# Sixteen units of one batch in place of eight units of two: slots for inputs, stacks and values, and a new step table

## The chip, the cores and the metric

The kernel runs on one core of one Trainium2 chip. A core has TensorE (PE) for matrix products, VectorE (DVE), ScalarE (ACT) and GpSimd (POOL) for elementwise work, and SyncE (SP), which here issues every DMA. The metric is the device time of one launch in microseconds, lower is better. The profile is of one execution. Its times count from the first instruction, and "PEclk" in it is TensorE's granted clock: 1.00 is the upper of its two levels (2.4 GHz), 0.50 the lower (1.2 GHz).

## What is computed

Four cross-attention blocks one after the other, on 16 batches of 128 tokens with 256 features. `ctx` is the same context in all four. Everything is float32, and no batch needs anything of another.

```python
def reference(x, ctx, mask0, mask1, ...):
    # block 0 ("a", then its MLP "b"): 16 heads of 16, keys and values from [ctx; x]
    q, (k, v) = x @ q_w + q_b, heads(concat([ctx, x]) @ kv_w + kv_b)
    o = softmax(where(mask0, q k^T / 16, -inf)) v @ out_w + out_b + x
    x1 = gelu(rmsnorm(o, w) @ mlp_w1 + b1) @ mlp_w2 + b2 + x
    # block 1 ("c"): 32 query heads of 8 over 8 key heads
    x2 = layernorm(softmax(q k^T / sqrt(8) + mask1) v @ Wo + bo + x1)
    # block 2 ("d"): one head of 16 over the 256 feature columns
    x3 = softmax(q k^T) applied to (Wv ctx + bv), + x2
    # block 3 (also "d"): one head of 256
    return x3 + alpha * softmax(q k^T / 16) (ctx w_v) w_o
```

## The kernel before

**Units and rounds.** A unit is two batches (`J = 2`, `T = 256` tokens); there are eight. The work of a unit is cut into named steps, and a hand-written table `ROUND` says in which order one round runs them: each row has a lag, and in round r the step works on unit r - lag. With lags 0 (LOAD) to 4 (FOURTH) up to four units are under way at once, block 0 of one beside the MLP of another, block 1 of a third and blocks 2 and 3 of a fourth. `PLAN` is the table written out for all rounds. Every engine runs its own part of the plan strictly in that order, so a step's place in the table sets what stands in front of it on each of the engines and in SP's queue.

**Banks.** Each stream (a, b, c, d) owns two PSUM banks of 128x512 and fills them in turn. `wait_bank` makes TensorE wait until the bank's reader is done; `made` and `read` are the counters of both sides.

**What follows what, inside a unit.** `a_project` projects queries and keys (L396). ScalarE evicts each twice (L731, L737: float32 and its bfloat16 rounding), and GpSimd and VectorE split the float32 rest into two more bfloat16 pieces (L1128, L887, L1133). `a_gather` on SP writes the pieces to DRAM (`q0d`, `k0d`, L337 and L340) and reads them back as stacks with one head's channels on the partitions (`q0s`, `k0s`, L343 and L346). `a_scores` (L444) multiplies them in 16 pair tiles per unit, and VectorE takes their maxima (L921). `a_split` and `a_maxima` put the maxima into the stack by one more small DMA; `a_weights` (L463) multiplies again in the other orientation with the maximum taken off, and ScalarE applies exp (L753). `a_attend`, `a_turn`, `a_join`, `a_out` end the block; `a_norm` is its rms norm. `b_norm`, `b_up` (L396, gelu L783), `b_down` (L521), `b_add` are the MLP. Then `b_turn`, `b_project` and `b_stack` make block 1's stacks in the same manner (`q1d`, `q1s`), `c_scores` (L555) with maxima by L983 and L985, `c_weights` (L572, VectorE L1009, exp L803), `c_attend` (L584), `c_turn`, `c_join`, `c_out`, `c_norm`. The steps that begin with d are blocks 2 and 3, and `d_output` issues the store of the result.

**One copy of everything.** Inputs, stacks, values and masks have one buffer each, for two batches. So `a_load` waits for the last reader of the unit before, and `a_gather` waits for its last `a_weights`. Several tiles lie on top of one another in the memory of the two weight tiles `p0` and `p1` (`q0f`, `k0f`, `up`, `p2`, `p3`, `q1f`, `x3_t`), with waits that keep their uses apart.

**The tail of the chain on SP.** For a unit the loads of the stacks are issued as

```python
sp.wait_ge(s_k0, 3 * u + 3)
sp.dma_start(k0d.rearrange("p (t c) h q -> (c h) p t q", t=KT), k0p[:]).then_inc(s_k0_gather, 16)
sp.wait_ge(s_k0_gather, 16 * (u + 1))
for of, to, n in ((0, 3, 3), (1, 1, 2), (2, 0, 1)):
    sp.dma_start(k0s[...], rows(k0d, of, n)).then_inc(s_k0_stack, 16)
```

Of the kernel before, what the change touches and what calls it, by code (L numbers as in the profile page):

```python
# [37 lines left out]
A_Q, A_K, A_V, A_S, A_M, A_ST, A_PV, A_OT, A_FT, A_OUT, A_NEXT = 0, 1, 3, 5, 21, 22, 30, 31, 42, 43, 10  # L40
# [6 lines left out]
ROUND = [
    (THIRD, "c_scores", 1, 3), (FIRST, "a_project", 0), (FIRST, "a_project", 1), (SECOND, "b_norm"),
    (FIRST, "a_project", 2), (FOURTH, "d_text"), (THIRD, "c_split"), (SECOND, "b_up", 0), (SECOND, "b_up", 1),
    (THIRD, "c_maxima"), (FOURTH, "d_output"), (FIRST, "a_stack"), (SECOND, "b_up", 2), (SECOND, "b_up", 3),  # L50
    (FIRST, "start"), (THIRD, "c_weights", 0, 0), (SECOND, "b_down", 0), (THIRD, "c_weights", 0, 1),
    (SECOND, "b_down", 1), (THIRD, "c_weights", 0, 2), (SECOND, "b_down", 2), (THIRD, "c_weights", 0, 3),
    (SECOND, "b_down", 3), (SECOND, "b_add"), (THIRD, "c_attend", 0), (THIRD, "c_weights", 1, 0),
    (THIRD, "c_weights", 1, 1), (FIRST, "a_gather"), (SECOND, "b_turn"), (THIRD, "c_weights", 1, 2),
    (FIRST, "a_scores", 0, 0), (THIRD, "c_weights", 1, 3), (SECOND, "b_project"), (FIRST, "a_scores", 0, 1),
    (THIRD, "c_turn", 0), (FIRST, "a_scores", 0, 2), (THIRD, "c_attend", 1), (SECOND, "b_keep"), (THIRD, "d_load"),
    (SECOND, "b_load"), (FIRST, "a_scores", 0, 3), (THIRD, "d_context", 0), (THIRD, "c_turn", 1),
    (FIRST, "a_scores", 1, 0), (THIRD, "d_context", 1), (SECOND, "b_stack"), (THIRD, "c_join"),
    (FIRST, "a_scores", 1, 1), (THIRD, "c_out", 0), (FIRST, "a_scores", 1, 2), (THIRD, "c_out", 1),
    (THIRD, "d_context_keys"), (THIRD, "c_norm", 0), (THIRD, "c_norm", 1), (FIRST, "a_scores", 1, 3),  # L60
    (THIRD, "c_norm", 2), (FIRST, "a_split"), (THIRD, "d_context_values"), (FIRST, "a_values", 0), (THIRD, "d_query"),
    (FIRST, "b_residual"), (FIRST, "a_maxima"), (FIRST, "b_keys"), (THIRD, "d_scores"), (FIRST, "a_values", 1),
    (SECOND, "c_scores", 0, 0), (FIRST, "a_weights", 0, 0), (FIRST, "a_weights", 0, 1), (THIRD, "d_scale", 0),
    (SECOND, "c_scores", 0, 1), (FIRST, "a_weights", 0, 2), (FIRST, "a_weights", 0, 3), (SECOND, "c_scores", 0, 2),
    (THIRD, "d_scale", 1), (THIRD, "d_turn", 0), (FIRST, "a_attend", 0), (SECOND, "c_scores", 0, 3),
    (FIRST, "a_weights", 1, 0), (FIRST, "a_weights", 1, 1), (THIRD, "d_turn", 1), (SECOND, "c_residual"),
    (SECOND, "c_scores", 1, 0), (FIRST, "a_weights", 1, 2), (THIRD, "d_attend"), (FIRST, "a_weights", 1, 3),
    (SECOND, "c_scores", 1, 1), (FIRST, "a_turn", 0), (FIRST, "a_residual"), (FIRST, "a_attend", 1),
    (FIRST, "a_turn", 1), (THIRD, "d_x"), (LOAD, "a_load"), (SECOND, "c_scores", 1, 2), (FIRST, "a_join"),
    (THIRD, "d_text_scores"), (FIRST, "a_out"), (FIRST, "a_norm"),  # L70
# [1167 lines left out]
```

## Time and profile before

| | us |
|---|---|
| median of 3 runs (818.1 to 828.07) | 821.08 |
| the profiled execution | 815.04 |
| its span, first to last instruction | 813.2 |
| TensorE busy | 652.7 (80%) |
| VectorE busy | 467.4 (57%) |
| ScalarE busy | 341.5 (42%) |
| GpSimd busy | 135.5 (17%) |
| DMA, share of the 16 engines' span | 33% |
| mean granted clock | 0.887 |

A matmul's end in the profile is modelled, and neighbours overlap in it: the pace of a stream of matmuls is read from the starts of two groups, not from the mean duration of one. A float32 matmul appears as two records, each with its own weight load, and a bfloat16 matmul or a transpose as one. A round is read between the first query projections of two units (`bank_a<-h_t,wq`).

### The profile page before, as it was taken

Reading aid. Unit: us, or ns where it says so; the run is one execution under the profiler, and the core shown is the slowest. Engines: PE = TensorE matmul, PEld = TensorE weight load, DVE = VectorE, ACT = ScalarE, POOL = GpSimd, SP = SyncE. Lnnn points to the kernel's source line nnn. Section 1 sums busy time; section 2 is a strip of 40 time slices with the busy share of each in tenths; the row PEclk is TensorE's granted clock in tenths of the full one; section 3 lists DMA queues with packets and bytes.
Section 4 is the critical chain, followed back from the end, with each engine's and each line's share of the span. In section 5 each row is a group of like instructions: output and inputs, shape, how many; then the busy total and the mean of one; then the engine's idle time right before and its main releaser. Section 6 shows DMA issues by size and latency. Waiting matters only on the chain.

```text
span 813.2 us, 12761 instructions
## 1 busy us (share of the span) xinstructions
PE 652.7 (80%) x4592; PEld 454.3 (56%) x4592; DVE 467.4 (57%) x1922; ACT 341.5 (42%) x701; POOL 135.5 (17%) x109
## 2 busy tenths in 40 slices
PE   3277856898989798997899798979897987976685
PEld 2235643665577566764687466745674666654243
DVE  3050216545966577656766587658764876456552
ACT  2104500555255625553346326652655253641242
POOL 4300303030401121121203040304021210020000
PEclk9757978699989989998889899989999899995587
DMA  9801175008420824072503641183209220130100
GB/s 283 207 13 42 41 149 117 25 27 178 102 53 2 197 67 107 2 178 52 141 2 94 124 115 41 37 181 91 65 7 210 64 53 1 42 97 17 42 0 14
DMA packets 46158, 66.67 MB, mean 82 GB/s; under 512 B 3976, under 2 KB 37776, under 8 KB 43728
## 3 DMA queue, kind: packets, MB, share of 16 engines
q1 hardware_dynamic: 46096, 65.86, 33.2%
q8 instruction: 37, 0.61, 0.3%
q14 instruction: 25, 0.20, 0.1%
HBM read 49.14 MB, written 15.99 MB: 80 GB/s over the span
## 4 chain that ended last, share of the span: by engine, by line
PE 54%; issue 15%; DVE 11%; DMA 10%; ACT 7%; SPq 2%; POOL 2%; POOLq 0%; DVEq 0%; ACTq 0%
PE bank_b L396 10%; PE bank_a L396 9%; PE bank_b L521 7%; DMA q1s<-q1d 6%; DVE m L921 5%; PE bank_a L473 4%; PE bank_c L555 4%; ACT p L753 3%; PE bank_c L584 3%; PE bank_a L463 3%; PE bank_c L572 2%; PE bank_a L444 2%; DVE p L1009 2%; PE bank_d L669 2%; DMA q1d<-q1p 1%
## 5 line engine op out<-in xcount | busy, mean ns | idle before, releaser
L985 DVE CUSTOM_DVE_ANT_0 masked<-bank_c,m_l 128x128 f32<-128x128 f32 x512 | 113.3, 286 | 21.4 <-issue 21.1
L921 DVE TENSOR_REDUCE m<-bank_a 128x2 f32<-128x512 f32 x128 | 81.8, 681 | 66.6 <-PE bank_a L444 65.6
L1009 DVE TENSOR_TENSOR p<-bank_c,m_s 128x512 f32<-128x512 f32 x128 | 82.0, 686 | 57.7 <-PE bank_c L572 56.7
L803 ACT ACTIVATE p<-p 128x512 f32<-128x512 f32 x128 | 77.2, 628 | 57.3 <-DVE p L1009 56.0
L444 PE MATMUL bank_a<-k0s,q0s 97*128 97x256 bf16 x256 | 53.6, 319 | 52.1 <-issue 43.4
L753 ACT ACTIVATE p<-bank_a 128x512 f32<-128x512 f32 x128 | 70.0, 595 | 24.7 <-PE bank_a L463 23.4
L444 PEld LDWEIGHTS bank_a<-k0s,q0s 97*128 97x128 bf16 x256 | 21.6, 107 | 79.7 <-issue 47.0
L521 PE MATMUL bank_b<-w_down,p 128*128 128x256 f32 x256 | 60.8, 382 | 3.4 <-ACT p L783 3.4
L463 PE MATMUL bank_a<-q0s,k0s 100*128 100x128 bf16 x512 | 50.7, 237 | 14.1 <-ACT p L753 10.4
L396 PE MATMUL bank_b<-n_t,w_up 128*128 128x256 f32 x256 | 59.8, 388 | 1.7 <-ACT p L783 1.0
L555 PE MATMUL bank_c<-k1s,q1s 72*128 72x128 bf16 x512 | 46.4, 237 | 18.4 <-DMA q1s<-q1d 15.2
L572 PE MATMUL bank_c<-q1s,k1s 75*128 75x512 bf16 x128 | 48.5, 426 | 11.8 <-DVE p L1009 4.8
L521 PEld LDWEIGHTS bank_b<-w_down,p 128*128 128x128 f32 x256 | 47.8, 189 | 15.6 <-ACT p L783 7.2
L396 PEld LDWEIGHTS bank_b<-n_t,w_up 128*128 128x128 f32 x256 | 48.9, 194 | 10.3 <-ACT n_t L775 2.3
L1150 POOL TENSOR_TENSOR rs<-ms,power 128x2 f32<-128x2 f32 x8 | 5.6, 701 | 284.2 <-DVE ms L949 284.2
L555 PEld LDWEIGHTS bank_c<-k1s,q1s 72*128 72x128 bf16 x512 | 36.2, 107 | 27.1 <-DMA q1s<-q1d 17.7
L463 PEld LDWEIGHTS bank_a<-q0s,k0s 100*128 100x128 bf16 x512 | 33.8, 105 | 27.9 <-ACT p L753 22.6
L985 DVE DVE_READ_ACCUMULATOR2_ANT m<- 128x1 f32 x512 | 42.7, 83 | 0.0
L1128 POOL TENSOR_TENSOR p<-kv1f,k1p 64x256 f32<-64x256 f32 x8 | 5.3, 663 | 215.2 <-PE bank_c L584 190.4
L396 PE MATMUL bank_a<-wv,h_t 128*128 128x256 f32 x128 | 39.0, 459 | 0.4 <-DVE m L921 0.4
L473 PE MATMUL bank_a<-p,v 128*32 128x128 f32 x1024 | 36.7, 304 | 0.7 <-ACT p L753 0.7
L584 PE MATMUL bank_c<-p,v 128*32 128x512 f32 x256 | 34.2, 655 | 2.7 <-ACT p L803 1.6
(165 smaller groups left out, 1113.4 us busy)
## 6 DMA issues: line engine op xcount, KB each, us to landing
q1s<-q1d SPq DMA_DIRECT2D x24, 384.0 KB
k0d<-k0p SPq DMA_DIRECT2D x8, 768.0 KB, 4.4
k0s<-k0d SPq DMA_DIRECT2D x8, 768.0 KB, 7.3
k0s<-k0d SPq DMA_DIRECT2D x8, 512.0 KB, 10.0
q0d<-q0p SPq DMA_DIRECT2D x8, 384.0 KB, 2.8
q0s<-q0d SPq DMA_DIRECT2D x8, 384.0 KB, 5.3
q1d<-q1p SPq DMA_DIRECT2D x8, 384.0 KB, 3.0
k1s<-k1d SPq DMA_DIRECT2D x24, 96.0 KB
```

What stands on the lines that cost most here:

```text
L396: mm = pe.matmul(dst, lhs(t), rhs(t), start=(t == 0), stop=(t == KT - 1))
L444: mm = pe.matmul(tile("a", u, k)[:, (h % 2) * 2 * P:(h % 2 + 1) * 2 * P], q0s[0:S0 + 1, h, j * P:(j + 1) * P], k0s[0:S0 + 1, h, j * 2 * P: ...
L463: mm = pe.matmul(tile("a", u, k)[:, (h % 4) * P:(h % 4 + 1) * P], k0s[0:R0, h, (2 * j + s) * P:(2 * j + s + 1) * P], q0s[0:R0, h, j * P:(j ...
L473: mm = pe.matmul(tile("a", u, A_PV + A_NEXT * j)[32 * c:32 * c + 32, g * P:(g + 1) * P], v0[:, j, s, 4 * g + c, :], p0[:, s, 4 * g + c, :] ...
L521: mm = pe.matmul(tile("b", u, B_DOWN)[:, j * H:(j + 1) * H], up[:, m, j * P:(j + 1) * P], w_down[:, m, :], start=(m == 0), stop=(m == MT - 1))
L555: mm = pe.matmul(tile("c", u, k)[:, g * P:(g + 1) * P], q1s[0:S1, kv * G1 + g, j * P:(j + 1) * P], k1s[0:S1, kv, j * P:(j + 1) * P], start ...
L572: pe.matmul(tile("c", u, k)[:, :].rearrange("p (g q) -> p g q", g=G1), k1s[0:R1, kv, j * P:(j + 1) * P], q1s[0:R1, kv * G1:(kv + 1) * G1, ...
L753: act.activation(p0[:, s, 4 * g:4 * g + 4, :].rearrange("p h q -> p (h q)"), tile("a", u, k)[:, :], ACT.Exp, scale=1.0 / D0).then_inc(read ...
L803: act.activation(rows, rows, ACT.Exp).then_inc(s_exp1, 1)
L921: dve.tensor_reduce(m0[:, j, 2 * n:2 * n + 2], tile("a", u, k)[:, :].rearrange("p (h n) -> p h n", h=2), AX_X, ALU.max, negate=True).then_ ...
L985: ins = dve.tensor_tensor_reduce(masked[:, k % 2, g, :], tile("c", u, k)[:, g * P:(g + 1) * P], m_l[:, j, :], 1.0, LOWEST, ALU.add, ALU.ma ...
L1009: dve.tensor_tensor(p1[:, kv * G1:(kv + 1) * G1, :], tile("c", u, k)[:, :].rearrange("p (g s) -> p g s", g=G1), m_s[:, j:j + 1, :].broadca ...
```

## The change

A unit becomes one batch. There are sixteen units, each with half the columns, and a table with lags 0 to 5, so 21 rounds in place of 12. Everything that was two batches wide is one wide: the float32 projections stream 128 or 256 columns instead of 256 or 512, evictions likewise, and steps that ran once for each of the unit's two batches (`a_scores`, `a_weights`, `c_scores`, `c_weights`, `a_attend`, ...) run once per unit. `b_up` is two steps with four hidden blocks each, where it was four with two. What crosses engines has slots: `h_t`, the stacks, their DRAM images, `v0`, the masks, `x2` and `x3` two, `x_a`, `v1` and `res1` three. The tiles that lay in `p0` and `p1` have memory of their own, except the fused weights at the start. `a_project`, `a_stack` and `a_gather` of a unit now stand in the round ahead of its `a_scores` (lag LOAD). The two input loads of `h_t` are one. `d_query` streams 128 columns, and `m0p` has three columns in place of five.

```diff
-J = 2
-UNITS = B // J
-T = J * P
+UNITS = B
+SLOTS, X_SLOTS, V_SLOTS, R_SLOTS = 2, 3, 3, 3
-LOAD, FIRST, SECOND, THIRD, FOURTH = 0, 1, 2, 3, 4
+LOAD, FIRST, SECOND, THIRD, FOURTH, FIFTH = 0, 1, 2, 3, 4, 5
 ROUND = [
-    (THIRD, "c_scores", 1, 3), (FIRST, "a_project", 0), (FIRST, "a_project", 1), (SECOND, "b_norm"),
+    (FOURTH, "d_scale"), (SECOND, "b_down", 1), (SECOND, "b_add"), (SECOND, "b_turn"), (THIRD, "c_weights", 3),
...
-        h_t = sb("h_t", [P, KT, J, 2, P])
-        q0s, k0s = sb("q0s", [P, NH0, T], BF16), sb("k0s", [P, NH0, 2 * T], BF16)
-        q0f = p0_flat[:, 0:KT * T].rearrange("p (t q) -> p t q", t=KT)
-        up = p0_flat[:, 2048:2048 + MT * T].rearrange("p (m q) -> p m q", m=MT)
+        h_t = sb("h_t", [P, SLOTS, KT, 2, P])
+        q0s, k0s = sb("q0s", [P, SLOTS, NH0, P], BF16), sb("k0s", [P, SLOTS, NH0, 2 * P], BF16)
+        q0f, k0f = sb("q0f", [P, KT, P]), sb("k0f", [P, KT, 2 * P])
+        n_t, up = sb("n_t", [P, KT, P]), sb("up", [P, MT, P])
...
-        k0d = nc.dram_tensor("k0d", (3, D0, NH0, 2 * T), BF16, kind="Internal").ap()
+        k0d = nc.dram_tensor("k0d", (SLOTS, 3, D0, NH0, 2 * P), BF16, kind="Internal").ap()
...
             def a_gather(u):
-                before_made(sp, "a", u, A_ST + 7 + A_NEXT)
+                slot = u % SLOTS
+                before_made(sp, "a", u, A_ST + 7, back=SLOTS)
...
-                sp.dma_start(k0d.rearrange("p (t c) h q -> (c h) p t q", t=KT), k0p[:]).then_inc(s_k0_gather, 16)
+                sp.dma_start(k0d[slot].rearrange("p (t c) h q -> (c h) p t q", t=KT), k0p[:]).then_inc(s_k0_store, 16)
...
             def b_up(u, n):
                 if n == 0:
                     wait_read(pe, "b", u, B_NT)
                 wait_bank(pe, "b", u, B_UP + n)
-                for m in (2 * n, 2 * n + 1):
-                    mm = dense(tile("b", u, B_UP + n)[:, (m % 2) * T:(m % 2 + 1) * T], lambda t: w_up[:, t, m * P:(m + 1) * P], lambda t: n_t[:, t, :])
+                for m in range(4 * n, 4 * n + 4):
+                    mm = dense(tile("b", u, B_UP + n)[:, (m % 4) * P:(m % 4 + 1) * P], lambda t: w_up[:, t, m * P:(m + 1) * P], lambda t: n_t[:, t, :])
                 mm.then_inc(made["b"], 1)
```

The order of the instructions on TensorE, from the last product of a unit's block 0 on. Of the kernel before, in a full round (`wo,p` is `a_out`, `h_t` with `wq` and `wk` is `a_project` of the next unit, `ident,y0n` is `b_norm`, `n_t,w_up` is `b_up`):

```order
L396 MATMUL bank_a<-wo,p 128x256 x4
L555 MATMUL bank_c<-k1s,q1s 128x128 x8
L396 MATMUL bank_a<-h_t,wq 128x256 x4
L396 MATMUL bank_a<-h_t,wk 128x512 x2
L504 MATMUL bank_b<-ident,y0n 128x128 x4
L396 MATMUL bank_a<-h_t,wk 128x512 x2
L691 MATMUL bank_d<-ident,p 128x128 x2
L396 MATMUL bank_b<-n_t,w_up 128x256 x8
```

The same place in the changed kernel (`wo,f0t` is `a_out`):

```order
L383 MATMUL bank_a<-wo,f0t 128x256 x2
L383 MATMUL bank_a<-h_t,wk 128x256 x4
L524 MATMUL bank_b<-ident,kv1f 128x128
L595 MATMUL bank_d<-wv,ctx_d 128x128 x2
L487 MATMUL bank_b<-ident,y0n 128x128 x2
L621 MATMUL bank_d<-k,q 128x256 x2
L551 MATMUL bank_c<-q1s,k1s 128x512 x2
L383 MATMUL bank_b<-n_t,w_up 128x128 x16
```

The key projection of the next unit still follows `a_out` directly, the query projection has gone ahead of it, and the whole of `b_up` stands behind four small steps.

TensorE around the first use of block 0's stacks (L444 before, L431 after). Before:

```order
L584 MATMUL bank_c<-p,v 32x512 x8
L572 MATMUL bank_c<-q1s,k1s 128x512 x4
L530 MATMUL bank_b<-ident,x 128x128 x4
L572 MATMUL bank_c<-q1s,k1s 128x512 x2
L444 MATMUL bank_a<-k0s,q0s 128x256 x4
L572 MATMUL bank_c<-q1s,k1s 128x512 x2
L396 MATMUL bank_b<-x_t,wq 128x256 x4
```

After:

```order
L503 MATMUL bank_b<-w_down,up 128x256 x4
L511 MATMUL bank_b<-ident,x 128x128 x2
L551 MATMUL bank_c<-q1s,k1s 128x512 x2
L662 MATMUL bank_d<-vv,p3t 128x256
L383 MATMUL bank_b<-x_t,wq 128x128 x4
L629 MATMUL bank_d<-ident,p 128x128 x4
L561 MATMUL bank_c<-p,v 32x512 x8
L431 MATMUL bank_a<-k0s,q0s 128x256 x4
```

`a_scores` now stands behind `c_attend` (L561), which needs the last exps of block 1's weights, and behind block 1's query projection.

## Rows read from the trace of the kernel before

**Rows 1.** The page's busy line, and the span with its granted clock.

```profile
PE 652.7 (80%) x4592; PEld 454.3 (56%) x4592; DVE 467.4 (57%) x1922; ACT 341.5 (42%) x701; POOL 135.5 (17%) x109
core 0: 813.2 us, clock 0.887
```

**Rows 2.** Windows: stretch, length, busy (x count) of PE, PEld, DVE, ACT, POOL, clock, DMA.

```profile
12.30:86.00 73.70, 47.23 (x298) 28.64 (x299) 16.34 (x30) 16.88 (x32) 8.97 (x6) 0.75 0.40 117
426.70:511.80 85.10, 74.61 (x576) 53.32 (x574) 57.98 (x240) 42.19 (x87) 16.26 (x13) 0.96 0.37 89
597.10:682.30 85.20, 75.97 (x569) 54.27 (x567) 57.66 (x239) 42.19 (x87) 16.26 (x13) 0.94 0.34 80
```

**Rows 3.** Timeline of TensorE: first stack product, first projections, the last matmul.

```profile
44.65 1.01 PE L444 MATMUL bank_a<-k0s,q0s 97*128 97x256 bf16 x4 [14.49 <-issue]
...
430.66 1.88 PE L396 MATMUL bank_a<-h_t,wk 128*128 128x512 f32 x4
432.38 0.38 PE L691 MATMUL bank_d<-ident,p 128*128 128x128 f32 x2
...
459.60 1.01 PE L444 MATMUL bank_a<-k0s,q0s 97*128 97x256 bf16 x4 [3.71 <-issue]
...
508.70 1.06 PE L396 MATMUL bank_d<-kk,p 128*128 128x128 f32 x8
509.59 1.95 PE L396 MATMUL bank_a<-wo,p 128*128 128x256 f32 x8
```

**Rows 4.** Timeline of SP: DMA issues around the stacks of one unit.

```profile
442.58 0.36 SPq L340 DMA_DIRECT2D k0d<-k0p  x1
...
447.01 1.24 SPq L346 DMA_DIRECT2D k0s<-k0d  x3
```

**Rows 5.** The page's DMA issues: count, KB each, median us to landing.

```profile
k0d<-k0p SPq DMA_DIRECT2D x8, 768.0 KB, 4.4
q0d<-q0p SPq DMA_DIRECT2D x8, 384.0 KB, 2.8
q0s<-q0d SPq DMA_DIRECT2D x8, 384.0 KB, 5.3
q0s<-q0d SPq DMA_DIRECT2D x8, 256.0 KB, 6.6
```

**Rows 6.** Timeline of VectorE: maxima of block 1 (two starts of a tile) and of block 0.

```profile
460.30 1.29 DVE L921 TENSOR_REDUCE m<-bank_a 128x2 f32<-128x512 f32 x2 [3.62 <-PE bank_a L444]
461.50 1.28 DVE L1009 TENSOR_TENSOR p<-bank_c,m_s 128x512 f32<-128x512 f32 x2
...
489.97 0.29 DVE L985 CUSTOM_DVE_ANT_0 masked<-bank_c,m_l 128x128 f32<-128x128 f32 x1
...
490.83 0.29 DVE L985 CUSTOM_DVE_ANT_0 masked<-bank_c,m_l 128x128 f32<-128x128 f32 x1
```

**Rows 7.** Timeline of ScalarE: evictions, table loads, gelu, exp.

```profile
429.44 0.84 ACT L731 ACTIVATE q0p<-bank_a,cols 128x256 bf16<-128x256 f32 x2
435.87 1.57 ACT L783 ACTIVATE p<-bank_b,cols 128x256 f32<-128x256 f32 x4
440.98 0.84 ACT L783 ACTIVATE p<-bank_b,cols 128x256 f32<-128x256 f32 x2 [0.89 <-PE bank_b L396]
441.83 1.28 ACT L803 ACT_TABLE_LOAD   x1
443.13 1.15 ACT L803 ACTIVATE p<-p 128x512 f32<-128x512 f32 x2
490.31 4.42 ACT L753 ACTIVATE p<-bank_a 128x512 f32<-128x512 f32 x8 [1.24 <-PE bank_a L463]
```

**Rows 8.** Groups by line and shape: count, busy us, mean ns, idle before.

```profile
L1026 DVE TENSOR_TENSOR y<-bank_c,res 128x256 f32<-128x256 f32 x16 | 6.6, 411 | 3.9 <-PE bank_c L396 3.9
L1075 DVE TENSOR_TENSOR x<-bank_d,x 128x512 f32<-128x512 f32 x8 | 5.5, 692 | 11.5 <-PE bank_d L669 11.5
L1128 POOL TENSOR_TENSOR p<-p,q0p 128x512 f32<-128x512 f32 x8 | 9.3, 1161 | 17.6 <-ACT q0p L731 17.6
```

More of the change, by code:

```diff
@@ L46 @@
-LOAD, FIRST, SECOND, THIRD, FOURTH = 0, 1, 2, 3, 4
-ROUND = [
-    (THIRD, "c_scores", 1, 3), (FIRST, "a_project", 0), (FIRST, "a_project", 1), (SECOND, "b_norm"),
[L49 to L70, printed above, removed]
@@ L138, in signal, with signals @@
             return stack.enter_context(nc.semaphore(name))
+        def signals(name, slots):
+            return [signal(f"{name}{n}") for n in range(slots)]
         wq0, wk0, wv0, wo0 = (sb(n, [P, KT, H]) for n in ("wq0", "wk0", "wv0", "wo0"))
@@ new lines, in build @@
+        q0d = nc.dram_tensor("q0d", (SLOTS, 3, D0, NH0, P), BF16, kind="Internal").ap()
+        k0d = nc.dram_tensor("k0d", (SLOTS, 3, D0, NH0, 2 * P), BF16, kind="Internal").ap()
+        q1d = nc.dram_tensor("q1d", (SLOTS, 3, D1, NH1, P), BF16, kind="Internal").ap()
+        k1d = nc.dram_tensor("k1d", (SLOTS, 5, D1, KV1, P), BF16, kind="Internal").ap()
+        bank = {s: [stack.enter_context(nc.psum_tensor(f"bank_{s}{n}", [P, 512], F32)) for n in range(BANKS[s])] for s in BANKS}
+        made = {s: signal(f"{s}_made") for s in BANKS}
@@ L310, in _ @@
             load_weights(((wq0, "wq0"), (cols, "cols"), (wk0, "wk0")), s_weights0)
-            a_load(0)
+            load(0)
             load_weights(((wv0, "wv0"), (bv0, "bv0"), (bo0, "bo0"), (ident, "ident")), s_weights0)
@@ L315, in _, with a_load @@
                           (beta, "beta"), (wq2, "wq2"), (wk2, "wk2"), (wv2, "wv2"), (bv2, "bv2")), s_weights)
-            def a_later_load(u):
+            def a_load(u):
                 if u > 0:
-                    a_load(u)
+                    load(u)
             def start(u):
@@ L383, in d_output @@
                 wait_read(sp, "d", u, D_OUT)
-                sp.dma_start(out[u], x3[:]).then_inc(s_out, 16)
-            each_round(sp, dict(start=start, a_load=a_later_load, a_gather=a_gather, a_maxima=a_maxima, b_load=b_load, b_stack=b_stack,
+                sp.dma_start(out[u], x3[:, u % SLOTS]).then_inc(s_out[u % SLOTS], 16)
+            each_round(sp, dict(start=start, a_load=a_load, a_gather=a_gather, a_maxima=a_maxima, b_load=b_load, b_stack=b_stack,
                                 c_maxima=c_maxima, d_load=d_load, d_output=d_output))
-            sp.wait_ge(s_out, 16 * UNITS)
+            for slot in range(SLOTS):
+                sp.wait_ge(s_out[slot], 16 * UNITS // SLOTS)
         @block.tensor
@@ L536, in b_project @@
                 for m in range(KT):
-                    mm = dense(tile("b", u, B_Q)[:, m * T:(m + 1) * T], lambda t: wq1[:, t, m * P:(m + 1) * P], lambda t: x1_t[:, t, :])
+                    mm = dense(tile("b", u, B_Q)[:, m * P:(m + 1) * P], lambda t: wq1[:, t, m * P:(m + 1) * P], lambda t: x1_t[:, t, :])
                 mm.then_inc(made["b"], 1)
@@ L1028, in c_norm, with c_out @@
+            def c_out(u):
+                dve.wait_ge(s_res1, u + 1)
+                before(dve, s_x2, u)
+                wait_made(dve, "c", u, C_OUT)
+                dve.tensor_tensor(y1[:], tile("c", u, C_OUT)[:, 0:H], res1[:, u % R_SLOTS, :], ALU.add).then_inc(read_of("c", u, C_OUT), 1)
             def c_norm(u, part):
                 if part == 0:
-                    for j in range(J):
-                        wait_read(dve, "c", u, C_OUT + j)
-                        dve.bn_stats(st1[:, j, :], y1[:, j, :]).then_inc(s_ln, 1)
+                    wait_read(dve, "c", u, C_OUT)
+                    dve.bn_stats(st1[:], y1[:]).then_inc(s_ln, 1)
```

871 lines of the change are left out of this document (404 added, 467 removed).

## The prediction

> **What bounds the kernel now.** The page first: TensorE is busy 80% of the span, VectorE 57%, ScalarE 42% [rows 1]. Next the windows by round, which show three phases [rows 2]. In the first round (12.3 to 86.0) TensorE has 47.2 us of work in 73.7. A full round takes 85.1 or 85.2 with 75 to 76 busy on TensorE, 58 on VectorE, 42 on ScalarE. The last full one ends at 682.3 and the span at 813.2 [rows 1, 2], so 131 us of drain follow. Eight units cost 682 us, of which only the six full rounds (171 to 682, about) are dense; fill and drain are some 200 us of latency chains. The timeline of TensorE shows what a full round still waits for: the stacks of block 0 (3.71 us under "issue" before L444, a DMA being what is late, since the loads were issued 12 us earlier) [rows 3, 4]. The rest are many waits under 1.5 us.
>
> Two things set the time: the length x of a round of one batch (today a half round, 42.6 us) and what lies at the ends.
>
> **Work per batch hardly changes.** TensorE's paces: a float32 record of 512 columns takes 0.43 us (four in 430.66 to 432.38), so 0.215 per 256, and one of 128 takes 0.111 (eight in 508.70 to 509.59) [rows 3]. Halving 60 records per pair of batches costs 60 x (2 x 0.111 - 0.215) = 0.4 us in 85. On VectorE 256 columns take 411 ns and 512 take 692 [rows 8]: each of the five such instructions per round costs 130 ns more in two pieces, and some forty short ones are paid twice, which I estimate at 3 us a round, so 29 us a batch becomes 31. ScalarE: 256 columns pace at 0.42 (two in 0.84), gelu at 0.39, a table load is 1.28 [rows 7]. With 128 columns at 0.28 (my estimate from the 0.55 of 512 columns, eight exps in 4.42, and the 0.42) and two table loads per batch in place of one, 21 us becomes about 25. All stay under 40, so the round is set not by an engine's sum but by a loop through several.
>
> **The loop, leg by leg.** In the new order `a_out` of unit u is followed by the key projection of u + 1, whose stacks `a_scores` of u + 1 needs in the next round, and `a_out` of u + 1 closes the loop.
>
> Leg 1, `a_out` to the last key piece: two times two records of `a_out` 0.9, eight of the projection 1.7, drain 0.2; four evictions of 256 columns at 0.36 to 0.42, 1.5; GpSimd's rest of 512 elements 1.2 [rows 8]; VectorE's copy, behind the two adds of `c_weights` 0 that the table puts ahead of it (1.3), 0.4 more; GpSimd's two last pieces 0.6 + 1.2. With what overlaps: **8.6**.
>
> Leg 2, the gather. Today the key store is issued at 442.58 and the product starts at 459.60: 17.0 us [rows 3, 4]. After the change the store carries 384 KB, which is today's `q0d` store: 2.8 instead of 4.4. The key reads become 384, 256 and 128 KB in the very rows of today's `q0s` reads: up to 6.6 [rows 5]. The third is issued 0.9 after the first. Sum 2.8 + 0.9 + 6.3 = **10.0**. Nothing bounds it below but 8.5, half of today; above, 17.0 if only count and not size mattered.
>
> Leg 3, `a_scores` to `a_out`, is VectorE's: 8 block-0 maxima at 0.60 (460.30 to 461.50 for two), 8 tiles of block-1 maxima at 0.86 (489.97 to 490.83) [rows 6], together 11.7; between and behind them o1, x3, `a_split`, y1, m0t, the layer norm, the text maximum, x2, v0, o0, `c_split`: 6.8 by halves of today's; first tile 0.4 and about 2.5 of waits where two banks turn over. **21.4**. TensorE has 18 of its 32 us of work in this leg by the paces above, ScalarE less.
>
> Sum 8.6 + 10.0 + 21.4 = 40.0 at the upper clock. A second loop runs through TensorE's order: from `a_out` over `b_norm`, `b_up`, ScalarE (n_t, block 2's exps 0.9, exps 1.2, load 1.3, gelu 2.3, load 1.3, exps 2.3, x1_t 0.4, exps 1.2), then `c_attend` 1.8, then `a_scores`: 18.2 + 21.4 = 39.6. The two are even, so curing one gives nothing. Clock: full rounds were granted 0.94 to 0.96 [rows 2], which is about 5% of what is paced by TensorE; I add 2.0 for it and 0.6 for small handoffs. **x = 42.6**, by chance today's half round: the full rounds do not get faster, because what slots save in waiting the fixed costs and the short loop give back.
>
> On the tables: a load of 1.28 us starts directly behind the gelu before it (440.98 + 0.84 = 441.82, load at 441.83), and the exp starts directly behind the load, so a switch costs 1.3 [rows 7]. Sixteen more are 20.5 us of ScalarE, and lie in the second loop, where both are counted.
>
> **The ends.** First stack product now at 44.65 [rows 3]; it waits for the gather, which gets 7 shorter: 37.6. From there 15 periods to that of the last unit, 15 x 42.6 = 639, less 4 as the first has no block 1. Leg 3 with its clock 22.4, to the last `a_out`. The tail today is 131 from the end of the last full round; half is 65.5, and as latencies (a DMA landing in 2.8 to 6.6 [rows 5], the norm's hop over GpSimd) do not halve I take 72. Sum 37.6 + 639 - 4 + 22.4 + 72 = **767** of span against 813.2. The profiled execution took 1.84 more than its span: 769 against 815.04, 0.943, and on the median of 821.08 **775**. One us of x is 15 us of time.
>
> The slots themselves cost nothing: buffers are only larger, and what they remove (`a_load` and `a_gather` behind the unit before) is not on either loop. SP issues 28 DMAs a batch instead of 29 for two, at 0.36 to 0.41 us each [rows 4]; 11 us of issuing in a period of 42.6 lie beside the loops, except those counted in leg 2.
>
> **Rivals.**
> *The gather does not shrink.* The slower side, one mechanism: leg 2 stays near today's 17.0, since q0 and q1 now leave in runs of 256 bytes and reads of half the size still pay the same start. Each us over 10.0 lengthens x by one. At 13.1 the kernel is even, from 14.1 on it is slower by 2%; at 17.0 it would be 775 + 15 x 7 = 880. For it: reads of 256 and 384 KB take 5.3 to 6.6 with no order by size [rows 5], and today's leg is a sum of such starts. Against: the same rows give 384 KB at 2.8 where 768 take 4.4. The Trainium skill ("DMA: Bandwidth & Descriptors", Specifications) wants at least 512 bytes in a transfer for line rate. That speaks for this rival; no row here has the 256-byte runs. Chance 0.15.
> *Small instructions.* Fixed costs and handoffs are larger than I count: x = 45, 811, within 2%. For it: VectorE's 411 against 346 for half of 692 [rows 8]; that leg 3 has some thirty VectorE instructions, and 0.08 us more on each is all it takes. Chance 0.20.
> *A switch of tables that costs double.* If ScalarE stood idle as long again around each load (2 x 1.28), the second loop would be 2.6 longer, 42.2, and x 44.8: 775 + 15 x 2.2 = 808. Against it stand the two starts without a gap [rows 7]. Chance 0.03. The Trainium skill ("ScalarE: Activation LUTs", What ACT_TABLE_LOAD costs) adds a drain of 1.38 us to every load; the trace of before has none.
> *TensorE becomes the bound.* The two-bank waits vanish in the interleave, and x falls to 39.5 (37.5 us, half of today's busy 75, plus 2): 728. Against: leg 3's 18.5 us of VectorE work cannot shrink. Chance 0.07.
>
> **How the numbers follow.** Forecast with x from 40.7 to 44.5: 0.55, 746 to 804. The median of this kernel can be told from no change at about 2%, so 804.7 and 837.5 are the borders; x = 44.5 and 46.7 there. Faster: forecast and the TensorE case, 0.62. Same: the dearer switch and most of the small-instruction case, 0.22. Slower: the gather and the upper end of small instructions, 0.16. Range 745 to 842 (x 40.6 to 47.0) leaves out 0.07 below and 0.11 above.
>
> **What would show it.** In the changed profile: TensorE's first query projections of successive units 42 to 43 apart in the middle; VectorE 30 to 32 busy per round; key store issue to first L431 near 10; the wait at L431 under 2 us; from the last `a_out` to the end 70 to 75. Wrong if that store-to-product stretch is 14 or more, if c_attend (L561) rather than the stack is what L431 sits behind by several us (then the second loop was underrated), or if the first period is as long as the others and the tail over 85.

## The result, and the profile after

| | before | after | forecast |
|---|---|---|---|
| median, us | 820.97 | 761.03 (758.19 to 765.76, 4 runs) | 775 (745 to 842) |
| ratio | | 0.9295, 95% 0.9245 to 0.9345 | 0.943 |
| span of the profiled execution | 813.2 | 760.7 | 767 |

Faster by 7%. Medians here and below are of all executions of a kernel, and the ratios leave out one slower execution, 820.31 of one_slot. The page's busy line, and the span with its granted clock, answer to [rows 1]:

```profile
PE 646.1 (85%) x5200; PEld 478.6 (63%) x5200; DVE 483.0 (63%) x2185; ACT 401.9 (53%) x965; POOL 155.2 (20%) x213
core 0: 760.7 us, clock 0.934
```

TensorE's busy time changed little (6.6 less); VectorE has 15.6 more and ScalarE 60 more. What fell is idle time: on TensorE from 160.5 us to 114.6. The windows by round (columns as in [rows 2]) are the first round, a full one, a full one at a lower clock, and the drain behind the last `a_out`:

```profile
11.20:53.60 42.40, 28.32 (x162) 19.58 (x163) 8.08 (x17) 9.68 (x22) 5.00 (x6) 0.68 0.47 147
386.90:428.10 41.20, 37.16 (x326) 28.11 (x325) 29.57 (x137) 24.85 (x61) 9.27 (x13) 1.00 0.36 93
428.10:470.90 42.80, 38.75 (x326) 29.51 (x325) 29.30 (x137) 24.82 (x61) 9.26 (x13) 0.96 0.35 89
682.90:760.70 77.80, 59.70 (x297) 38.60 (x296) 38.74 (x165) 30.14 (x75) 4.86 (x8) 0.77 0.11 28
```

A round at full clock takes 41.2, and several in a row do so to 0.1 us. VectorE has 29.6 of work in it and ScalarE 24.9 (forecast 30 to 32, and 25). TensorE is busy 37.2 of 41.2: that is the line to remember. Of the twelve full rounds (134.35 to 638.57) six are granted 1.00; the others, at 0.96 or 0.92, take 42.2 to 43.8, and the mean of all twelve is 42.0.

TensorE's timeline around the stack product, and the first product of the whole run (against 44.65 and 459.60 in [rows 3]), then SyncE's issues for the same unit (against [rows 4]):

```profile
32.18 0.60 PE L431 MATMUL bank_a<-k0s,q0s 97*128 97x256 bf16 x4 [2.19 <-DMA k0s<-k0d]
...
404.26 0.44 PE L511 MATMUL bank_b<-ident,x 128*128 128x128 f32 x2 [0.62 <-DVE x L904]
...
407.00 1.92 PE L561 MATMUL bank_c<-p,v 128*32 128x512 f32 x16
408.86 0.39 PE L431 MATMUL bank_a<-k0s,q0s 97*128 97x256 bf16 x2
```

```profile
398.51 0.38 SPq L325 DMA_DIRECT2D k0d<-k0p  x1
399.69 1.26 SPq L328 DMA_DIRECT2D q0s<-q0d  x3
401.69 1.23 SPq L331 DMA_DIRECT2D k0s<-k0d  x3
```

From the key store to the product 10.35 us pass, where 17.0 did. In mid-run the product now carries no wait; it follows `c_attend` (L561) at once. The page's issues of the stores and key reads (against [rows 5]):

```profile
k0d<-k0p SPq DMA_DIRECT2D x16, 384.0 KB, 2.8
k0s<-k0d SPq DMA_DIRECT2D x16, 384.0 KB, 4.5
k0s<-k0d SPq DMA_DIRECT2D x16, 256.0 KB, 5.0
q0d<-q0p SPq DMA_DIRECT2D x16, 192.0 KB, 2.3
```

### The profile page after: what moved, and what is told of

Read it like the earlier page. It is cut to its first block, busy times and chain, and to the rows that moved or that the text cites. A ratio compares the mean times of both kernels' runs of the same rounds, so it can differ in the third digit from the quotient of the medians.

```text
span 760.7 us, 15297 instructions
## 1 busy us (share of the span) xinstructions
PE 646.1 (85%) x5200; PEld 478.6 (63%) x5200; DVE 483.0 (63%) x2185; ACT 401.9 (53%) x965; POOL 155.2 (20%) x213
## 4 chain that ended last, share of the span: by engine, by line
PE 34%; DVE 30%; issue 19%; ACT 10%; DMA 3%; POOL 2%; SPq 1%; DVEq 0%; ACTq 0%; POOLq 0%
DVE masked L932 10%; PE bank_a L383 7%; DVE m L868 7%; PE bank_b L503 4%; PE bank_c L561 3%; PE bank_d L383 3%; ACT L739 3%; PE bank_b L383 2%; ACT up L739 2%; DVE p L951 2%; PE bank_a L431 2%; ACT p L790 2%; ACT p L758 2%; DVE m L932 2%; PE bank_c L383 2%
## 5 line engine op out<-in xcount | busy, mean ns | idle before, releaser
L503 PE MATMUL bank_b<-w_down,up 128*128 128x256 f32 x256 | 61.5, 383 | 6.4 <-ACT up L739 6.4
L431 PE MATMUL bank_a<-k0s,q0s 97*128 97x256 bf16 x256 | 50.1, 290 | 16.6 <-DVE m L868 8.9
L383 PEld LDWEIGHTS bank_b<-n_t,w_up 128*128 128x128 f32 x512 | 60.2, 196 | 5.4 <-ACT n_t L732 5.1
L383 PE MATMUL bank_b<-n_t,w_up 128*128 128x128 f32 x512 | 61.6, 280 | 1.7 <-ACT n_t L732 1.7
L503 PEld LDWEIGHTS bank_b<-w_down,up 128*128 128x128 f32 x256 | 47.3, 190 | 20.7 <-ACT up L739 13.4
L1059 POOL TENSOR_TENSOR q0f<-q0f,q0p 128x256 f32<-128x256 f32 x16 | 10.7, 670 | 224.4 <-ACT q0p L692 224.4
L431 PEld LDWEIGHTS bank_a<-k0s,q0s 97*128 97x128 bf16 x256 | 17.3, 99 | 55.1 <-DVE m L868 36.9
L536 PE MATMUL bank_c<-k1s,q1s 72*128 72x128 bf16 x512 | 46.0, 232 | 4.7 <-DMA q1s<-q1d 2.7
L460 PE MATMUL bank_a<-p,v 128*32 128x128 f32 x1024 | 41.2, 328 | 3.5 <-ACT p L711 3.5
L536 PEld LDWEIGHTS bank_c<-k1s,q1s 72*128 72x128 bf16 x512 | 34.0, 103 | 14.9 <-DVE m L932 6.1
L1102 POOL TENSOR_TENSOR rs<-ve,power 128x1 f32<-128x1 f32 x16 | 11.5, 721 | 149.0 <-DVE ve L977 149.0
L551 PE MATMUL bank_c<-q1s,k1s 75*128 75x512 bf16 x128 | 40.6, 395 | 1.4 <-DVE p L951 0.7
L460 PEld LDWEIGHTS bank_a<-p,v 128*32 128x32 f32 x1024 | 35.2, 132 | 7.3 <-ACT p L711 6.5
L766 ACT ACTIVATE f1t<-bank_c 128x256 f32<-128x256 f32 x16 | 6.1, 383 | 56.6 <-PE bank_c L577 56.6
```

Of the source, the lines that this page charges most:

```text
L383: mm = pe.matmul(dst, lhs(t), rhs(t), start=(t == 0), stop=(t == KT - 1))
L431: mm = pe.matmul(tile("a", u, A_S + n)[:, (h % 2) * 2 * P:(h % 2 + 1) * 2 * P], q0s[0:S0 + 1, slot, h, :], k0s[0:S0 + 1, slot, h, :], star ...
L460: mm = pe.matmul(tile("a", u, A_PV)[32 * c:32 * c + 32, g * P:(g + 1) * P], v0[:, u % SLOTS, s, 4 * g + c, :], p0[:, s, 4 * g + c, :], sta ...
L503: mm = pe.matmul(tile("b", u, B_DOWN)[:, 0:H], up[:, m, :], w_down[:, m, :], start=(m == 0), stop=(m == MT - 1))
L536: mm = pe.matmul(tile("c", u, C_S + kv)[:, g * P:(g + 1) * P], q1s[0:S1, slot, kv * G1 + g, :], k1s[0:S1, slot, kv, :], start=True, stop=True)
L551: pe.matmul(tile("c", u, C_ST + kv)[:, :], k1s[0:R1, slot, kv, :], q1s[0:R1, slot, kv * G1:(kv + 1) * G1, :].rearrange("r g q -> r (g q)") ...
```

## The experiments

Each kernel is the changed one with one edit, unless it says otherwise. "Period" is the distance of two successive query projections in mid-run at a granted clock of 1.00 (rounds with a wait of their own are named in the text), read from the profile (one_slot and old_order have no such round there; their clock stands beside). All ratios are to the kernel before, timed beside each kernel on the same chip.

| kernel | period | span | median | ratio (95%) |
|---|---|---|---|---|
| changed | 41.2 | 760.7 | 761.03 | 0.9295 (0.9245 to 0.9345) |
| gather_plus | 41.8 to 42.3, once 41.2 | 773.1 | 773.91 | 0.9413 (0.9369 to 0.9458) |
| no_switch | 40.5 | 745.4 | 751.36 | 0.9151 (0.9101 to 0.9200) |
| half_maxima | 40.1 | 753.2 | 749.75 | 0.9181 (0.9125 to 0.9237) |
| values_twice | 42.1 | 772.2 | 772.97 | 0.9449 (0.9401 to 0.9497) |
| one_slot | 44.6 (0.96) | 815.3 | 812.55 | 0.9869 (0.9792 to 0.9947) |
| old_order | 55.0 to 57.7 (0.91 to 0.85) | 997.4 | 1005.54 | 1.2238 (1.2117 to 1.2359) |
| tuned | 42.4 | 775.2 | 776.49 | 0.9510 (0.9468 to 0.9552) |
| tuned_swap | 42.1 | 771.0 | 774.01 | 0.9469 (0.9422 to 0.9516) |
| text_late | 41.2 | 756.7 | 758.51 | 0.9273 (0.9200 to 0.9345) |
| tuned3 | 41.8 | 776.7 | 773.00 | 0.9426 (0.9360 to 0.9493) |

### Does the gather bind, and how much room has it? (gather_plus)

```diff
                 sp.wait_ge(s_k0_store, 16 * (u + 1))
+                sp.dma_start(late[:], mask0[u]).then_inc(s_late, 16)
+                sp.wait_ge(s_late, 16 * (u + 1))
                 for of, to, n in ((0, 3, 3), (1, 1, 2), (2, 0, 1)):
```

> Between the landing of the key store and the three key reads SyncE issues one more load of 0.5 KB and waits for it, which makes the gather of block 0 longer by some 2.2 to 2.6 us and nothing else. Theory: the gather has about 0.9 us of room under ScalarE and c_attend, so the period grows by 1.3 to 1.7 us, to about 42.7 at full clock, the wait for the stacks stands before L431 in every round with about 1.5 us, span about 783. Rival A (the gather is hidden): period 41.2, span 761. Rival B (the gather alone sets the period, c_attend is just in its shadow): all of it, period 43.6, span about 797.

SyncE's timeline and TensorE's, of this kernel (L434 is the stack product here):

```profile
409.62 0.24 SPq L331 DMA_DIRECT2D late<-in_mask  x1
411.11 1.23 SPq L334 DMA_DIRECT2D k0s<-k0d  x3
```

```profile
417.38 0.60 PE L434 MATMUL bank_a<-k0s,q0s 97*128 97x256 bf16 x4 [0.52 <-DMA k0s<-k0d]
```

The delay was 1.5 (409.62 to 411.11) and not 2.2 to 2.6. The wait for the stacks came back, 0.3 to 1.0 in every full round but one, and the period grew by 0.6 to 1.1 (in the round without the wait, not at all). So the gather's room was mostly 0.4 to 0.9 us: it is nearly on the path, as the theory has it. "Hidden" (0) and "alone" (all 1.5) both fail.

### Is ScalarE's loop the one ahead of it? (no_switch)

```diff
-    ... ACT.Gelu_apprx_tanh, bias=b_up[:, m:m + 1])
+    ... ACT.Identity, bias=b_up[:, m:m + 1])
```

> The gelu of block 0's MLP is replaced by a plain copy with bias (Identity), so ScalarE never changes its table in a round; this changes the output of the MLP and nothing of its size. Theory (two nearly even loops): the period at full clock, 41.2 us, is now set by the second loop (ScalarE, then c_attend L561, then the stack product L431), and the gather lies about 0.9 us under it. Without two loads of 1.28 us the second loop falls by 2.6, the gather binds after 0.9: period 40.3, wait for the stacks at L431 visible in every round (about 0.5 to 1.5 us), span 760.7 - 15 x 0.9 = about 747. Rival A (only the ScalarE loop counts, the gather has plenty of room): period 38.6, span about 722. Rival B (an engine's work sets the period: TensorE busy 37.2 of 41.2, or VectorE): period 41.2, span about 760.

The period fell by 0.7 for 2.56 us taken off ScalarE. That ScalarE's chain was the one ahead is right, and it was so by little (forecast 0.9). But the wait for the stacks that the theory wanted in its place came in one full round only (0.90 before the product at 567.00): in the others the first product still has no wait in front of it, and TensorE runs from `c_attend` into it without a gap.

```profile
400.02 0.60 PE L629 MATMUL bank_d<-ident,p 128*128 128x128 f32 x4
400.74 1.92 PE L561 MATMUL bank_c<-p,v 128*32 128x512 f32 x16
402.60 0.61 PE L431 MATMUL bank_a<-k0s,q0s 97*128 97x256 bf16 x4
```

A third limit stands at 40.5, and on this side of the loop it is TensorE's own row of work: from `a_out` (384.11) to the product (402.60) 18.5 us pass, TensorE is busy in 17.6 of them, and its only wait is the 0.62 before `b_turn`. Whether leg 3 is TensorE's too is what the next two runs ask.

### Whose is leg 3, VectorE's or TensorE's? (half_maxima, values_twice)

```diff
-    dve.tensor_reduce(m0[...], tile("a", u, A_S + n)[:, :].rearrange("p (h n) -> p h n", h=2), AX_X, ...
+    dve.tensor_reduce(m0[...], tile("a", u, A_S + n)[:, :].rearrange("p (h n) -> p h n", h=2)[:, :, P:], AX_X, ...
```

```diff
             def d_context_values(u):
                 wait_bank(pe, "d", u, D_VV)
+                dense(tile("d", u, D_VV)[:, 0:H], lambda t: ctx_td[:, t, :], lambda t: val3[:, t, :])
```

> VectorE takes block 0's maxima over the 128 keys of x alone, half of every tile (this leaves out half of the keys in the maximum, nothing in size elsewhere): 8 instructions fall from 0.60 to about 0.34, so VectorE has 2.1 us less to do in leg 3, which is common to both loops. Theory as predicted (leg 3 is VectorE's): the period falls by all of it, 41.2 to 39.1, span about 729. Rival (TensorE's own row of work sets leg 3 and VectorE only adds the short waits that stand before L431, 1.1 us in a round, and before L438 and block 3's scores, 0.5): period 39.6 to 40.2, span 737 to 746. Rival (leg 3 is neither's, its second half of exps and handoffs sets it): period 41.2.

> The four matmuls of block 3's context values (L383, bank_d<-val,ctx_td, 409.31 to 410.18) are issued twice: 0.87 us more of TensorE in a round, at a place where VectorE is busy with maxima; the output stays as it was. Theory as predicted (leg 3 is VectorE's, TensorE has room there): period grows by 0 to 0.3, span 761 to 766. Rival (TensorE's own row of work sets the period): the period grows by 0.87 to 42.1, span about 774.

0.87 us of TensorE work cost 0.9 of period, the whole of it, and 2.1 us less of VectorE gave back 1.1. Both numbers are as the rival of each run has them. The windows tell where they arise. They are the stretch from the first L431 to L438 (the transpose of the split maxima) and the rest of leg 3 up to `a_out`, of the changed kernel, of half_maxima, and the first stretch of values_twice (columns as in [rows 2]):

```profile
408.86:416.38 7.52, 6.92 (x49) 4.98 (x45) 6.80 (x17) 1.75 (x4) 0.67 (x1) 1.00 0.56 130
416.38:430.92 14.54, 12.39 (x170) 9.85 (x169) 11.77 (x91) 7.85 (x19) 1.23 (x2) 1.00 0.20 57
```

```profile
403.64:410.10 6.46, 6.46 (x49) 5.10 (x45) 4.82 (x17) 1.75 (x4) 0.67 (x1) 1.00 0.52 131
410.10:424.64 14.54, 12.39 (x170) 9.85 (x169) 11.76 (x91) 7.85 (x19) 1.22 (x2) 1.00 0.23 66
```

```profile
457.73:466.11 8.38, 7.77 (x53) 5.80 (x49) 6.85 (x17) 1.75 (x4) 0.67 (x1) 1.00 0.50 115
```

All of both effects lies in the first stretch: 7.52, 6.46 and 8.38. In the changed kernel VectorE works through it without a pause, from its first maximum at 409.36 to 416.2, and TensorE is the one that stops (0.19 and 0.21 before L431, and other gaps too short to be listed). So VectorE sets this stretch, and it does so by 1.1 us only: in half_maxima TensorE is busy all 6.46 of it. In values_twice the second pair of maxima waits for TensorE:

```profile
458.23 1.29 DVE L869 TENSOR_REDUCE m<-bank_a 128x2 f32<-128x512 f32 x2 [0.34 <-PE bank_a L431]
460.32 1.29 DVE L869 TENSOR_REDUCE m<-bank_a 128x2 f32<-128x512 f32 x2 [0.81 <-PE bank_a L431]
```

The added products stand between the two pairs of stack products, in front of VectorE's unbroken run (in the changed kernel the four maxima follow one another, 2.52 us from 409.36). They cost their full length because VectorE had no pause there to absorb them. They do not show that TensorE's row sets the leg: 6.46 and 0.87 are 7.33, less than the 7.52 of VectorE.

"Leg 3 is VectorE's" therefore holds for its first 7.5 us, with 1.1 us between VectorE and TensorE, and "TensorE has room there" does not hold. The other 14.5 us, where TensorE is busy 12.4 and VectorE 11.8, are the same in both kernels; no run here shows which engine's row sets them. Over the whole run half_maxima gained less than 15 times 1.1: nine of its twelve full rounds were granted less than 1.00 against six of the changed kernel's, and two of these (both at 0.92) also waited 1.2 and 1.4 for block 1's gather, q1s, before L536.

### What the slots are worth (one_slot)

```diff
-SLOTS, X_SLOTS, V_SLOTS, R_SLOTS = 2, 3, 3, 3
+SLOTS, MASK_SLOTS, X_SLOTS, V_SLOTS, R_SLOTS = 1, 2, 3, 3, 3
...
```

(the lines of block 1's masks take `MASK_SLOTS`)

> Inputs, stacks, their images in DRAM, values, x2 and x3 get one copy in place of two (the masks of block 1 keep two, without which the table cannot run). The prediction said that slots are on neither loop. If that is right: period within 0.5 us of 41.2, span 755 to 770. Rival: h_t with one copy can only be loaded when b_keys (L418, 385.96) has read it, and its query projection stands 0.9 us behind it (386.90); issue 0.4 and landing 2.9 put the projection at about 389.9, and a_join and a_out behind it, so the period grows by about 2.5 us to 43.7, span about 798, with a wait for a DMA before the first L383 of every round.

The rival is right, and a little more than that. SyncE can issue the load only when `b_keys` has read `h_t`, and the projection waits for it:

```profile
374.16 0.33 SPq L287 DMA_DIRECT2D h_t<-in_both_t  x1
```

```profile
373.74 0.39 PE L383 MATMUL bank_b<-h_t,wkv 128*128 128x128 f32 x2
373.96 0.60 PE L468 MATMUL bank_a<-ident,o0t 128*128 128x128 f32 x4
376.81 1.39 PE L383 MATMUL bank_a<-h_t,wq 128*128 128x128 f32 x8 [2.24 <-DMA h_t<-in_both_t]
```

The waits by what ended them, whole run (total, times, longest):

```profile
PE bank_a L383 <- DMA h_t<-in_both_t: 34.6, 15, 2.8
```

34.6 of the 54.6 us of span are this wait, so of all the copies taken away `h_t`'s is the one that counts most; no run takes it away alone. Much of the rest goes with the clock: no round here is granted more than 0.96, and in the changed kernel a round at 0.96 takes about 42.8 against 41.2. With single copies most of the gain is gone: 1.3% of the 7% is left.

### What the table is worth (old_order)

The table of the kernel before, with the rows for a unit's second batch left out:

```diff
-    (FOURTH, "d_scale"), (SECOND, "b_down", 1), (SECOND, "b_add"), (SECOND, "b_turn"), (THIRD, "c_weights", 3),
+    (FIRST, "a_project", 0), (FIRST, "a_project", 1), (SECOND, "b_norm"), (FOURTH, "d_text"), (THIRD, "c_split"),
...
```

> Units of one batch with all slots, but the step table of the kernel before, its rows for the second batch of a unit left out. Theory (latency loops set the period, and the table decides how long they are): with one batch the chain from c_turn over the layer norm and block 2 to block 3 (some 15 handoffs) has to fit into leg 3, and b_up, the exps and c_attend stand in one row behind the key projection, so the period is 48 to 55 us, the span 860 to 970, slower than the kernel before. Rival (smaller units alone bring the gain, the table hardly matters): period 41 to 43, span 755 to 790.

Slower than the kernel before by 22%, and slower than the theory's range too (periods of 55 and more, span 997.4): small units in the old order are a loss. TensorE's waits, whole run:

```profile
PE bank_c L551 <- DMA q1s<-m1t: 45.6, 16, 3.2
PE bank_c L536 <- DMA q1s<-q1d: 28.7, 13, 4.9
PE bank_b L383 <- ACT n_t L732: 28.4, 16, 2.0
PE bank_c L561 <- ACT p L758: 24.2, 16, 1.5
```

The expectation named the chain of blocks 2 and 3. What the waits name is different: the small DMA of block 1's maxima, its gather, and the way of the norm from VectorE to n_t. That in the kernel before the second batch's work covers these is an inference from its shorter waits; no run here isolates it.

### Where the gain lies: half as many batches (before_8, after_8)

```diff
-PLAN = [... for r in range(UNITS + FIFTH) for lag, name, *args in ROUND if 0 <= r - lag < UNITS]
+DONE = UNITS // 2
+PLAN = [... for r in range(DONE + FIFTH) for lag, name, *args in ROUND if 0 <= r - lag < DONE]
```

(the same in the kernel before, with FOURTH; SyncE's last wait counts DONE units)

> The kernel before with the first four of its eight units only: the plan stops there, and the other eight batches are left out. Its full rounds last 85.2 in the profile, so the span should be 813.2 - 4 x 85.2 = about 472, or 474 with what lies around it. Nothing here tells the theories apart; the other half of the pair does.

> The changed kernel with the first eight of its sixteen units only. Theory (most of the gain is at the ends): 760.7 - 8 x 41.9 = 425.5 of span, so 46 to 47 us less than the kernel before with as many batches; time per further batch 43 before and 42 after. Rival (the gain of 52 us is in the period, 3.3 us a batch): half of it, 26 us less than before, span about 446.

The medians are 469.46 and 426.47, 43 apart: nearer the theory's 46 to 47 than the rival's 26. Eight further batches cost 818.5 - 469.5 = 349.0 before (43.6 each; 818.5 is the kernel before, timed beside these two) and 761.0 - 426.5 = 334.5 after (41.8 each; 761.0 is the median of the result's table). What is left for zero batches is 120.5 and 92. So of the 57 to 60 us some 29 lie at the ends and 16 x 1.8 = 29 in the period. The spans of the profiled executions put less in the period: 813.2 - 467.8 = 345.4 and 760.7 - 424.7 = 336.0 are 43.2 and 42.0 a batch, so 19 us in the period and 33 at the ends. Both parts are real, and their shares are known to about 10 us.

### Four attempts at a better table (tuned, tuned_swap, text_late, tuned3)

```diff
-    (SECOND, "c_maxima"), (FIRST, "a_out"), ... (SECOND, "c_weights", 0), (FIRST, "b_up", 0), (LOAD, "a_stack"), (FIRST, "b_up", 1),
+    (SECOND, "c_maxima"), (LOAD, "a_stack", 0), (FIRST, "a_out"), ... (LOAD, "a_stack", 1), (FIRST, "b_up", 0), (FIRST, "b_up", 1), (SECOND, "c_weights", 0),
-    (FOURTH, "d_scale"), (SECOND, "b_down", 1), (SECOND, "b_add"),
+    (SECOND, "b_down", 1), (SECOND, "b_add"), (FOURTH, "d_scale"),
```

(`a_stack` n does the queries with 0 and the keys with 1, on VectorE and on GpSimd)

> Three moves in the step table, nothing else: a_stack is cut into its query part (now ahead of a_out) and its key part (ahead of the two adds of c_weights 0, 1.3 us of VectorE), c_weights 0 goes behind the second b_up, so that its two exps (1.18) no longer stand ahead of the gelu, and d_scale (0.8 of VectorE) goes behind b_add. Theory (two even loops): the gather leaves 1.3 us earlier, and of the waits in the second loop those before b_turn L511 (0.62) and before b_down L503 (0.43) go: period 40.2 to 40.6, span 745 to 752. Rival (what is taken out of one handoff turns up in the next): period 41.2, span 761.

tuned_swap, beside that:

```diff
-    (THIRD, "c_attend"), (FIRST, "a_scores", 0), (FOURTH, "d_context_values"),
+    (FIRST, "a_scores", 0), (THIRD, "c_attend"), (FOURTH, "d_context_values"),
```

> As tuned, and the first stack product a_scores 0 stands ahead of c_attend, so VectorE starts its maxima up to 1.9 us earlier, while TensorE does c_attend. It needs the stacks by about 406.5 in the times of the changed kernel, where they land at 407.9; the earlier key part gives 1.3 of that. Theory: the gather now binds alone, a wait for the stacks of up to 1 us returns before L431, and the maxima that lie beside c_attend save the 1.1 us of short waits: period 39.5 to 40.5, span 735 to 750. Rival (the gather's wait now stands in front of c_attend as well and costs more than the maxima save): period 41.2 or more, span from 761.

text_late, on the changed kernel:

```diff
-    (FOURTH, "d_text_scores"), (THIRD, "c_norm", 2),
+    (THIRD, "c_norm", 2),
...
-    (FIRST, "a_attend"), (SECOND, "c_scores", 3),
+    (FIRST, "a_attend"), (SECOND, "c_scores", 3), (FOURTH, "d_text_scores"),
```

> One row of the table moves: d_text_scores of block 3 (0.5 us of TensorE, and behind it a maximum on VectorE and an exp on ScalarE) from between the layer norm's parts to behind c_scores 3. Theory as half_maxima and values_twice left it (TensorE's row of work is the loop, with a few waits at handoffs in it): the wait of 0.35 that stands before this step goes, a_values and the first a_weights come 0.5 to 0.9 earlier if the maxima's small DMA (m0t to the stack, landing near 419.1) lets them, and the exps of block 0 start earlier by as much: period 40.4 to 40.9, span 748 to 756. Rival (the small DMA sets the start of a_weights, a wait for it takes the place): period 41.2, span 761.

tuned3, on the changed kernel, with the first of these two moves and then:

```diff
-    (FIRST, "a_attend"), (SECOND, "c_scores", 3), (FIRST, "b_keys"), (FIRST, "a_turn"), (SECOND, "c_split"),
-    (LOAD, "a_project", 0), (FIRST, "a_join"), (SECOND, "c_residual"),
+    (FIRST, "a_attend"), (FIRST, "b_keys"), (FOURTH, "d_text_scores"), (FIRST, "a_turn"), (SECOND, "c_scores", 3),
+    (LOAD, "a_project", 0), (FIRST, "a_join"), (SECOND, "c_split"), (SECOND, "c_residual"),
...
-    (SECOND, "c_maxima"), (FIRST, "a_out"), (FIRST, "a_norm"),
+    (FIRST, "a_out"), (SECOND, "c_maxima"), (FIRST, "a_norm"),
```

> d_text_scores goes behind b_keys, a_turn ahead of c_scores 3, and c_split and c_maxima one place later each. It takes the wait before d_text_scores (0.35) as text_late does, and the wait of a_join for o (0.55), since VectorE makes o before and not behind the last eight maxima of block 1. Theory: period 39.9 to 40.5, span 741 to 750. Rival (block 1's maxima then reach the stack too late, and c_weights 0, L551, waits for its small DMA q1s<-m1t by what was saved): period 41.2 or more, span from 761.

All four are faster than the kernel before, and none is measurably faster than the changed one; three are slower. In tuned the key store left earlier, 7.4 after `a_out` (313.25 to 320.67) instead of 8.8, and it brought nothing. The wait before `b_turn` stayed at 0.62, because it is the way from TensorE over VectorE and back and not VectorE's other work. And `c_weights` behind `b_up` met full banks, which `b_up` had hidden; `c_attend` then waited too:

```profile
323.08 0.39 PE L551 MATMUL bank_c<-q1s,k1s 75*128 75x512 bf16 x1 [0.46 <-DVE p L953]
323.68 0.39 PE L551 MATMUL bank_c<-q1s,k1s 75*128 75x512 bf16 x1 [0.21 <-DVE p L953]
...
331.76 1.92 PE L561 MATMUL bank_c<-p,v 128*32 128x512 f32 x16 [0.55 <-issue]
```

In text_late the wait of 0.35 before block 3's scores went, and the small DMA of block 0's maxima put the same 0.35 before `a_weights`, as its rival said:

```profile
374.79 0.72 PE L449 MATMUL bank_a<-q0s,k0s 100*128 100x128 bf16 x8 [0.35 <-DMA q0s<-m0t]
```

In tuned3 two new waits came, 0.5 each a round (L543 for the split maxima, `a_out` for `f0t`), in place of the 0.55 at `a_join`; its rival had the loss right, but named another wait. tuned_swap bought back 0.3 of tuned's 1.2.

## Why the prediction was right, and where it was not

- **The sum.** First product 32.2, from it to that of the last unit (660.82) 628.6, leg 3 22.1 (660.82 to 682.9), tail 77.8: 760.7. The forecast had 37.6, 635, 22.4 and 72. The largest errors, -5.4, -6.4 and +5.8, partly cancel.
- **The period.** 41.2 at full clock where 40.6 was forecast (40.0 and 0.6 for handoffs), and 0.8 us for the clock, not 2.0 (the twelve full rounds average 42.0, against 42.6). The clock term was mis-sized: it was read from rounds of the kernel before, none of which was granted more than 0.96 and in which TensorE stops for 3.71 before the stack product; the changed kernel has no stop over 0.7 in a full round, and half of these were granted 1.00.
- **"The full rounds do not get faster"** was wrong by 0.9 us a batch in the profiled rounds and by 1.8 in the medians of before_8 and after_8. The forecast compared 42.6 with half of 85.2 alone, but one full round of before takes 88.6 (338.1 to 426.7), and the five full rounds average 85.85, 42.9 a batch.
- **Leg 1**: 8.7, from `a_out` at 389.71 to the last key piece at 398.44 (forecast 8.6). **Leg 2**: 10.35 (forecast 10.0), of which 0.4 to 0.9 is waiting behind `c_attend`. The two loops are even to about 1 us: gather_plus gives the gather's room, and no_switch shows that ScalarE's chain was the one ahead. This step held best.
- **Leg 3** has its length (22.0 against 21.4) and VectorE's work (18.6 against 18.5). What failed is "TensorE has 18 of its 32 us of work in this leg", as if that left room: it has 19.3 of 37.2, more than VectorE. (The 32 does not agree with the 37.5 that the rival on TensorE uses.) In the first 7.5 us VectorE is the later of the two by 1.1, and 0.87 more of TensorE ahead of its maxima cost 0.9. In the other 14.5 neither engine is busy throughout, and what sets them stays open. That 21.4 came out near 22.0 is in part luck.
- **"The slots cost nothing, and what they remove is on neither loop"** is the step that failed most. It left out where the new order puts the readers of `h_t`: `b_keys` reads it 0.9 us ahead of the next unit's projection, and with one copy of everything the projection waits 34.6 us in all and the kernel takes 47 us longer by the ratios and 55 by the profiled spans. The forecast time did not rest on this step, since the changed kernel has the slots.
- **The tail**: 77.8 against 72. It halves worse than I took it to, and lies outside the 70 to 75 that was named as a sign; so do VectorE's 29.6 (30 to 32) and the periods of 41.2 at full clock (42 to 43).
- **Rivals.** *The gather does not shrink* (0.15) is refuted by 10.35 and the rows of the DMAs. *Small instructions* (0.20): VectorE's work came out at 29.6, under the 31 assumed. *Double price of a table*: ScalarE's timeline has load, gelu, load and exp with no gap between them.

```profile
396.93 1.28 ACT L739 ACT_TABLE_LOAD   x1
398.23 2.17 ACT L739 ACTIVATE up<-bank_b,cols 128x128 f32<-128x128 f32 x8
400.42 1.28 ACT L758 ACT_TABLE_LOAD   x1
401.71 2.19 ACT L758 ACTIVATE p<-p 128x512 f32<-128x512 f32 x4
```

- *TensorE becomes the bound* was given 0.07 at 39.5. Its time did not come, but it is closer than the forecast has it: with ScalarE or VectorE relieved (no_switch, half_maxima), TensorE's row is the next limit after 0.7 and 1.1 us, and 37.2 of the 41.2 us are its work.

## What to carry to other kernels

Halving the unit of a pipeline shortened fill and drain here, but it paid only with an order made for it (the old order lost 22%), and without second copies little of the gain was left. When two engines hand work to one another, compare the same stretch in three kernels: the one at hand, one with less work for the first engine, and one with more for the second. Look too at where the added work stands: in front of the other engine's unbroken run it costs its full length, whoever sets the rest of the stretch. In these runs a wait of half a microsecond in a dense order was mostly a way there and back, and moving a step away from it moved the wait to the next handoff.

## What was not expected of the hardware

More short packets did not raise the time that the DMA engines spent. The DMA view of the whole run before, then after (packets, volume, and how many are short; then the share of the main queue):

```profile
DMA packets 46158, 66.67 MB, mean 82 GB/s; under 512 B 3976, under 2 KB 37776, under 8 KB 43728
...
q1 hardware_dynamic: 46096, 65.86, 33.2%
```

```profile
DMA packets 74076, 66.84 MB, mean 88 GB/s; under 512 B 38912, under 2 KB 65040, under 8 KB 71056
...
q1 hardware_dynamic: 74000, 65.88, 33.2%
```

Ten times as many packets under 512 B, the same volume, the same share of a shorter span (270 us of it before, 253 after), and the 192 KB store of `q0d` in 2.3 us. The Trainium skill ("DMA: Bandwidth & Descriptors", Specifications) wants 512 bytes for line rate; the rows show no loss from it here, where the engines are busy a third of the time. They do not isolate the length of a run: the 384 KB store of the kernel before took 2.8 us, and half of that amount in the longer runs was not measured.
